# Where the closing waits for the last 27 row transfers stand: SyncE's program or GpSimd's

### What does this kernel compute?

```python
    t = _to_tokens(x)                        # 4096 rows of 128
    probs = softmax(_ln_t(t) @ W_g)
    top_w, top_idx = jax.lax.top_k(probs, 2) # two of eight experts
    h = gelu(einsum('bsh,ehf->bsef', _ln_t(t), w1) + b1, approximate=False)
    expert_out = einsum('bsef,efh->bseh', h, w2) + b2
    t = t + (top_w of the two experts * expert_out).sum()
```

### What does the change do?

The loop that waits for the scatters of tiles 49 to 75 leaves SyncE's program. The same loop stands in GpSimd's program behind its last scatter. No transfer and no arithmetic is changed.

```diff
@@ SyncE
                     sp.dma_start(row_of(t), brows.ap()[bass.ds(tile_of[t - HALF] * P, P), :])\
                         .then_inc(loaded[(t - HALF) % LOADS], 16)
-            for t in range(TILES - RING, TILES):
-                scattered(sp, t)
-
 
         @block.gpsimd
@@ GpSimd
                 scatter(t)
                 for g in range(LEAD + 2 * t, min(HALF, LEAD + 2 * t + 2)):
                     gather(g)
+            for t in range(TILES - RING, TILES):
+                scattered(pool, t)
```

### Where does the old version spend its time?

One profiled execution on the slowest core, in us unless ns is written; L12 is line 12 of the kernel. 1 busy time (PEld: TensorE's weight loads), 2 busy tenths in 40 slices (PEclk: granted clock), 3 DMA queues, 4 the chain that ended last, 5 costly groups with the idle time before them and its releaser, 6 DMA issues.

```text
span 357.5 us, 7183 instructions
## 1 busy us (share of the span) xinstructions
PE 306.9 (86%) x2135; PEld 259.2 (73%) x2135; DVE 242.1 (68%) x641; ACT 220.0 (62%) x394; POOL 161.3 (45%) x176
## 2 busy tenths in 40 slices
PE   6999899799989799875033999999997999999991
PEld 4444697586779666542022999999997999999991
DVE  5677926557951037897891478877876778878871
ACT  1789929857955678634031578878774556656650
POOL 3180046460000003571014777777777777644542
PEclk9999999999999999999555699999999999999997
DMA  7780196000000390000042222222336437720010
GB/s 243 243 318 8 52 336 198 0 0 3 1 2 2 116 329 26 0 1 2 2 201 72 55 71 72 77 71 72 72 114 187 132 95 226 193 66 26 31 34 6
DMA packets 21086, 33.53 MB, mean 94 GB/s; under 512 B 5094, under 2 KB 14987, under 8 KB 20410
## 3 DMA queue, kind: packets, MB, share of 16 engines
q1 hardware_dynamic: 16282, 23.99, 21.6%
q0 software_dynamic: 4256, 9.08, 8.6%
q10 hardware_dynamic: 512, 0.00, 0.1%
HBM read 19.14 MB, written 14.99 MB: 95 GB/s over the span
## 4 chain that ended last, share of the span: by engine, by line
PE 61%; DVE 18%; ACT 8%; issue 6%; DMA 3%; POOL 2%; POOLq 0%; DVEq 0%; SPq 0%; ACTq 0%
PE bank L772 17%; PE bank L781 17%; DVE Z L1110 5%; PE bank L602 4%; PE bank L765 2%; PE bank L679 2%; PE bank L678 2%; PE bank L699 2%; PE bank L545 2%; DVE ZA L211 2%; POOL brows L512 2%; PE bank L706 2%; ACT sd L809 1%; PE bank L753 1%; PE bank L572 1%
## 5 line engine op out<-in xcount | busy, mean ns | idle before, releaser
L781 PE MATMUL bank<-Z,p2T 128*128 x608 | 82.4, 279 | 0.8 <-ACT p2T L943 0.6
L772 PE MATMUL bank<-xgT,p2T 128*128 128x128 f32 x608 | 82.7, 280 | 0.1
L943 ACT ACTIVATE p2T<-p2T 128x512 f32<-128x512 f32 x76 | 47.9, 630 | 51.1 <-DVE p2T L1303 50.3
L772 PEld LDWEIGHTS bank<-xgT,p2T 128*128 128x128 f32 x608 | 75.6, 195 | 0.4 <-issue 0.4
L781 PEld LDWEIGHTS bank<-Z,p2T 128*128 128x128 f32 x608 | 74.5, 193 | 1.5 <-issue 1.4
L1303 DVE TENSOR_TENSOR p2T<-bank,b1T 128x512 f32<-128x512 f32 x76 | 52.6, 692 | 11.6 <-PE bank L772 5.0
L949 ACT ACTIVATE p2T<-Z 128x512 f32 x76 | 46.6, 614 | 0.0
L240 POOL TENSOR_TENSOR XR<-XR,ZA 128x512 f32<-128x512 f32 x7 | 10.7, 1526 | 67.8 <-DVE ZA L235 67.8
L503 POOL DMA_INDIRECT ZA<-xrows,idx x31 | 29.8, 961 | 18.7 <-DVE idx L1289 9.5
L517 POOL DMA_INDIRECT out<-ZA x29 | 28.5, 982 | 21.6 <-DVE ZA L1318 19.8
L512 POOL DMA_INDIRECT brows<-ZA x31 | 31.0, 1001 | 9.4 <-issue 8.5
(11 more groups left out here) (242 smaller groups left out, 531.7 us busy)
## 6 DMA issues: line engine op xcount, KB each, us to landing
brows<-blank SPq DMA_DIRECT2D x1, 5016.0 KB
Z<-in_z SPq DMA_DIRECT2D x4, 1024.0 KB, 8.9
ZA<-brows SPq DMA_DIRECT2D x29, 132.0 KB, 2.3
xrows<-XR SPq DMA_DIRECT2D x1, 2176.0 KB, 6.5
Z<-in_w SPq DMA_DIRECT2D x1, 2048.0 KB, 9.2
ZB<-brows SPq DMA_DIRECT2D x9, 132.0 KB, 2.2
b2s<-in_b SPq DMA_DIRECT2D x1, 512.0 KB, 8.9
ZA<-xrows,idx POOLq DMA_INDIRECT x31, 2.6
```

Of the source, the lines that this page charges most:

```text
L772: mm = pe.matmul(bank[2 + n % 2][:, k * P:(k + 1) * P], w1t[:, n % 2, k * P:(k + 1) * P], xgT[:, n % 2, :], start=True, stop=True)
L781: mm = pe.matmul(bank[6 + n % 2][:, 0:P], hg[:, n % 2, k * P:(k + 1) * P], w2s[:, bass.ds(e * F + k * P, P)], start=(k == 0), stop=(k == K ...
L943: act.activation(hg[:, n % 2, :], hs[:, n % 2, :], ACT.Gelu).then_inc(s["fge"], 1)
```

### How long did it take before?

| | before |
|---|---|
| median of 3 runs | 362.05 us (360.92 to 363.0) |
| the profiled execution: its time, its span | 359.22 us, 357.5 us |
| busy: PE, DVE, ACT, GpSimd (POOL) | 86%, 68%, 62%, 45% |
| last L1318 of DVE ends | 351.0 us |
| last scatter (L517 of POOL) starts | 353.93 us |

### What happened to the run time?

About level: a run takes 0.34% more time than it did.

With the waits in GpSimd's program the kernel took 362.69 us (median) beside 361.2 us for the kernel before in the same runs: a ratio of 1.0034, 95% interval 1.002 to 1.0048. That is about 1.2 us more, clear of noise and within half a per cent. The profiled execution took 361.92 us, with a span of 360.0 us.

A forecast was written before the change was run, and what follows sets the result against it. The prediction took GpSimd's closing drain to set the end, starting only once the last wait is met at 356.1 us. Between 0.8 us saved and 1.2 us lost it took the middle, +0.2 us: 362.2 us, range 360.4 to 364.3 us.

The forecast's parts named there:

- GpSimd's drain, not SyncE's last wait, sets the end of the kernel before.: End of kernel: GpSimd's drain runs 3.54 us to 357.25; SyncE branches at 356.2 and stands until the meeting at 357.4.
- The waits themselves cost GpSimd at most 0.8 us and are hidden.: Behind GpSimd's last scatter: 27 waits of 17 to 28 ns, all but the last over before 356.1 us.
- How long the drain takes when it starts behind the landing.: GpSimd's closing drain from 356.1 us: the end falls near 356.4 or at 358.4 instead of 357.25.
- the middle: End of kernel: the middle of the two drain cases, +0.2 us, forecast as 362.2 us.
- the second value: GpSimd's closing drain: the 2.33 us are its own cost, so the end is at 358.4, 1.2 us later.
- the first value: GpSimd's closing drain: it only sees an idle engine, like VectorE's; end near 356.4, saving about 0.8 us.
- The idle 2.95 us ahead of the last scatter stay.: Ahead of GpSimd's last scatter: its 2.95 us late start stays, since the program ahead of it is the same.
- A longer program on GpSimd might bring a second such gap, about 365 us.: Behind GpSimd's waits: a second gap of 2.7 us with the drain's cost gives about 365 us; no separate chance given.
- Within 0.5%: Whole kernel: time within 0.5% of the kernel before, chance 0.64, beside 0.16 faster and 0.20 slower.
- no change that can be told: Whole kernel: the forecast 362.2 us, with +0.2 us at the end, counts as no change that can be told.

### Why was the prediction right in its range and off in its sum?

The main cause of the slowdown, 361.2 us to 362.69 us with a ratio of 1.0034, is that GpSimd's closing drain can no longer overlap the landing of the last scatter. Before, the drain stood right behind the scatter in GpSimd's program, and the first 1.2 of its 2.3 us ran while the transfer was still landing. After, the wait for that transfer stands between them, so the landing (2.2 us from the scatter's start) and the drain (2.28 us) come one behind the other. From the start of the last scatter to the end the trace shows 3.57 us before and 4.91 us after. With the wait for the last tile alone on GpSimd the stretch was 4.83 us and the ratio 1.0033; with the other 26 there and that one on SyncE it was 3.61 us; with all 27 on ScalarE it was 3.56 us and the ratio 0.9998.

Point by point:

- *GpSimd's drain, not SyncE's last wait, sets the end of the kernel before.* Right. In the kernel with the waits on ScalarE, as in the one before, the drain is what the meeting waits for: the waiting engine branches out at 358.9 us, the drain ends at 360.0 us.
- *The waits themselves cost GpSimd at most 0.8 us and are hidden.* The size was too small, the conclusion right. SyncE's 17 to 28 ns were carried over to GpSimd, whose rows show 13 wait instructions of 43 ns for the 27 waits, about 0.09 us from start to start and 1.1 us together. Where all but the last were put on GpSimd, the last of them started at 356.3 us, before the scatter left the engine at 356.48, and they cost nothing. They do cost 1.1 us where they can't overlap it: with a further drain put ahead of them, they began only when it was over.
- *How long the drain takes when it starts behind the landing.* This is the term of the sum that was mis-sized. The prediction named two values, an end 0.8 us earlier if the drain only sees an idle engine, and 1.2 us later if the 2.33 us belong to the drain, and summed with the middle, +0.2 us. The drain took 2.28 us on an engine that had been idle for 1.4 us, so the second value holds in full. The middle of the two was the time of neither case. What the prediction leaned on for the first value was VectorE's drain, which ended right with its engine's last operation, but GpSimd's own drain had ended 2.33 us behind its own, in the same rows.
- *The idle 2.95 us ahead of the last scatter stay.* Right: 2.95 us before and after. Nothing in these runs says what they are, but they do not depend on what follows the scatter, since they stood there unchanged whether a drain or the waits came behind it.
- *A longer program on GpSimd might bring a second such gap, about 365 us.* It did not come. The sum was also low: the 362.05 us that the prediction started from, 2.7 us for the gap and 1.2 us for the drain's cost make about 366 us.

So the range, 360.4 to 364.3 us, held 362.69 us, but it would have held the time of either case (361.2 or 363.2 us), and that it held says nothing for the middle. "Within 0.5%" was right; "no change that can be told" was not, since the interval, 1.002 to 1.0048, lies above 1. The same sum with the right term gives the difference: 1.2 us forecast for that case, 1.34 us in the trace.

On the records themselves: the scatter's record ended at 356.08 us in the changed kernel, and its packets moved between 356.6 and 356.9 us. The Trainium skill, "Perfetto Trace Analysis", section "DMA Instruction — SWDGE (GPSIMD)", says that the record of such a transfer ends when its descriptors are generated and not when the data have moved; the trace agrees, in that every packet moved behind the record's end. The Trainium skill, "VectorE: DVE Perf Modes", section "The DRAIN you can't avoid", gives the drains that the runtime (NRT) puts into a program's preamble and postamble as about 12 ns on all five engines. The drains at line 45 belong to the kernel's own program, and no run here shows whether the page means them too: SyncE's 7 ns in the kernel before are of that order, GpSimd's 2.28 us behind its indirect transfers are not.

### What carries over to other kernels?

Where an engine has a fixed closing cost, as GpSimd's drain here, put the waits for what it sent on another engine that has nothing left to do: the cost then runs beside the landing instead of behind it, and here ScalarE did as well as SyncE within the noise (ratio 0.9998, interval 0.9985 to 1.001). Closing waits that are met early cost nothing here where they ran beside the last scatter; then only the one that is met last counts, by what its program still has to do behind it. And where two mechanisms give two times, the rows of the same engine decide between them; the middle of the two is no forecast.

### What did the runs show of the hardware that was not expected?

- The first drain of GpSimd behind its 114 indirect transfers takes 2.28 us beyond the end of the engine's last operation. Whether the engine had just ended its last operation or had been idle for 1.4 us made no difference (2280 ns both times), and a memset in between takes none of it away. A second drain took 0.04 us, and 0.14 us with one more scatter between the two (one trace each). What the 2.28 us are spent on, these runs do not show.
- A first drain put one scatter earlier took 9.3 us beyond the end of its scatter, and the gap of 2.95 us ahead of the last scatter then did not follow as a gap of its own: from the end of the drain to the scatter passed 0.8 us. What GpSimd does in these stretches, and whether the gap and the drain have one cause, stays open. No instruction transfer and no other packet moved between 354 and 364 us of that kernel.
- The time of a run is longer than the span of its profile by an amount that differs between the kernels: 1.77 us in the kernel before, 1.75 us with only the last wait moved to GpSimd, 1.89 us with all 27 there, 2.08 us with all 27 on ScalarE (medians of 12 to 29 runs). What sets it stays open.
